# A later turn of the node rows in the sorting loop of a graph network kernel

**Profiler page.** How to read it: one execution, slowest core, us unless ns; L and a number is a source line. 1 busy time by engine, 2 the same in 40 slices (tenths; PEclk the granted TensorE clock), 3 DMA queues, 4 the chain that set the end, 5 groups by cost and what they waited for, 6 DMA issues and landing times. The chain is left out here.

```text
span 5629.9 us, 116145 instructions
## 1 busy us (share of the span) xinstructions
PE 4200.9 (75%) x23535; PEld 2799.0 (50%) x23536; DVE 4173.9 (74%) x9359; ACT 3147.9 (56%) x12311; POOL 3910.0 (69%) x3918
## 2 busy tenths in 40 slices
PE   1444444437988888888888887777777769999998
PEld 1333333326777777777777662332333224544454
DVE  6677777766877777777777666777777659888888
ACT  3111111115766666666667556666666648778777
POOL 2777777776766666666667337777777748878777
PEclk9677777777999999999999759999999979989988
DMA  8333333333322223322224123333333450000000
GB/s 294 124 121 109 119 112 116 117 90 97 94 84 87 83 82 85 87 83 82 88 81 88 28 76 106 104 107 107 107 107 107 101 44 5 5 4 5 5 4 5
DMA packets 272811, 471.56 MB, mean 84 GB/s; under 512 B 94695, under 2 KB 177754, under 8 KB 272298
## 3 DMA queue, kind: packets, MB, share of 16 engines
q0 software_dynamic: 115840, 243.64, 16.8%
q1 hardware_dynamic: 144454, 187.72, 11.4%
q10 hardware_dynamic: 12004, 34.83, 1.5%
HBM read 373.68 MB, written 92.28 MB: 83 GB/s over the span
## 5 line engine op out<-in xcount | busy, mean ns | idle before, releaser
L1061 POOL DMA_INDIRECT e_u<-u_table,e_rec x928 | 973.3, 1049 | 574.8 <-DVE e_v L1248 301.1
L1715 PE MATMUL m_p_q<-m_q,m_onehot 128*128 128x512 f32 x1856 | 906.3, 637 | 313.3 <-DVE mix_sum L1760 226.8
L1656 POOL DMA_INDIRECT m_q<-x_table,m_rec x928 | 899.0, 969 | 300.9 <-issue 268.7
L702 POOL DMA_INDIRECT records<-b_stage,b_islot x832 | 859.1, 1033 | 322.3 <-issue 205.8
L1760 DVE TENSOR_TENSOR mix_sum<-mix_sum,m_p_q 128x512 f32 x928 | 636.0, 685 | 207.1 <-DVE mix_sum L1760 110.3
L1715 PEld LDWEIGHTS m_p_q<-m_q,m_onehot 128*128 128x128 f32 x1856 | 358.0, 202 | 860.9 <-issue 859.1
L2034 ACT ACTIVATE f_prod<-f_p_u,f_agg 128x64 f32<-128x64 f32 x3136 | 681.6, 382 | 167.1 <-PE f_p_u L1945 153.3
L725 ACT COPY b_stage<-b_features 128x256 f32<-128x256 f32 x208 | 84.2, 405 | 969.6 <-DMA records<-b_stage,b_islot 913.5
L1200 ACT ACTIVATE e_h_t<-e_p_turn,gb 128x512 f32<-128x512 f32 x464 | 335.4, 773 | 385.2 <-PE e_p_turn L1107 382.8
L1124 PE MATMUL e_p_v<-w,e_h_t 128*128 x3712 | 525.8, 300 | 0.0
L1672 ACT ACTIVATE m_q<-m_q,m_rec 128x160 f32<-128x160 f32 x928 | 320.7, 416 | 349.2 <-DMA m_q<-x_table,m_rec 348.6
(11 more groups left out here) (307 smaller groups left out, 9610.3 us busy)
## 6 DMA issues: line engine op xcount, KB each, us to landing
b_line_b<-edge_lines SPq DMA_DIRECT2D x52, 1024.0 KB
records<-b_pad_rec ACTq DMA_DIRECT2D x1, 33408.0 KB, 107.2
e_rec<-records SPq DMA_DIRECT2D x58, 576.0 KB, 3.9
m_rec<-records SPq DMA_DIRECT2D x58, 576.0 KB, 4.1
b_features<-in_edge_attr_dram SPq DMA_DIRECT2D x207, 128.0 KB
e_u<-u_table,e_rec POOLq DMA_INDIRECT x928
m_q<-x_table,m_rec POOLq DMA_INDIRECT x928
records<-b_stage,b_islot POOLq DMA_INDIRECT x832, 2.4
```

Of the source, the lines that this page charges most:

```text
L702: nc.gpsimd.indirect_dma_start(dram["rec"], bass.IndirectOffsetOnAxis(ap=islot[0:rows, r, j:j + 1], axis=0), stage[0:rows, r, j, :], None) ...
L1061: nc.gpsimd.indirect_dma_start(u[:, r, j, :], None, dram["u"], bass.IndirectOffsetOnAxis(ap=index[:, q, j, R_COL:R_COL + 1], axis=0)).then ...
L1656: nc.gpsimd.indirect_dma_start(q[:, r, j, 0:QROW], None, dram["x1"], bass.IndirectOffsetOnAxis(ap=index[:, g, j, R_COL:R_COL + 1], axis=0))\
L1715: nc.tensor.matmul(p_q[s.slot(SUMS) * T + j][:, :], onehot[:, s.slot(SUMS), j, :], q[:, r, j, Q_X:QEND], start=True, stop=True).then_inc(s ...
```

**Old kernel.**

| what | value |
|---|---|
| time, median of 3 | 5625.42 us (5602.29 to 5642.58) |
| the profiled execution | 5631.61 us, span 5629.9 us |
| granted TensorE clock, mean | 0.873 |
| sorting loop, first to last scatter | 152.4 to 1263.9 us |
| busy in the 500 us from 1000 us on, with the loop's end | PE 305.84, DVE 351.07, ACT 191.80, POOL 367.96 us |
| busy in 100 us of the loop (900 to 1000 us) | PE 48.52, PEld 36.68, DVE 71.82, ACT 16.97, POOL 77.14 us |

**Task.**

```python
edge_index = jnp.stack([src, dst])          # row, col
concat = jnp.concatenate([xn[col], xn[row]], axis=-1)
logits = leaky_relu(concat @ w_att + b_att, 0.01)
flow_in = jnp.concatenate([xn[col], edge_attr], axis=-1)
# per direction (row < col, row > col):
attn = masked_softmax(logits, mask)         # over all edges of the direction
h = attn * flow_in
h = block(h, w1, b1, g1, be1)               # relu(layer_norm(h @ w1 + b1))
...
x = layernorm(x + first_layer(...))
x = layernorm(x + second_layer(...))
```

**Change tried.** On ScalarE the tails of a chunk (the four copies into the staging ring) run at a lag of two steps in place of one and last in the step; the copy of the transposed rows moves from lag 1 to lag 3, the copy of the products from lag 4 to lag 6. On TensorE the transpose moves from lag 0 to 2, the products from 2 and 3 to 4 and 5. The store of the table moves from lag 5 to 7. TensorE and ScalarE have 24 steps written out ahead of their loops in place of the least number that the lags ask for.

```diff
-def pipeline(eng, total, unroll, stages):
+def pipeline(eng, total, unroll, stages, lead=0):
 
 
     most = max(lag for lag, _ in stages)
-    lead = -(-(most + unroll) // unroll) * unroll
+    lead = max(lead, -(-(most + unroll) // unroll) * unroll)
     trips = (total - lead) // unroll
...
-                pipeline(sp, CHUNKS, 8, [(0, load_line), (1, load_features), (5, store_u)])
+                pipeline(sp, CHUNKS, 8, [(0, load_line), (1, load_features), (7, store_u)])
...
-                pipeline(act, CHUNKS, 8, [(1, tails), (0, stage_x), (1, copy_xt), (4, copy_u)])
+                pipeline(act, CHUNKS, 8, [(0, stage_x), (3, copy_xt), (6, copy_u), (2, tails)], 24)
...
-                pipeline(pe, CHUNKS, 8, [(1, look_up), (0, turn_x), (2, lambda s: make_u(s, 0)), (3, lambda s: make_u(s, 1)),
-                                         (2, fold), (1, rank)])
+                pipeline(pe, CHUNKS, 8, [(1, look_up), (2, turn_x), (4, lambda s: make_u(s, 0)), (5, lambda s: make_u(s, 1)),
+                                         (2, fold), (1, rank)], 24)
```

**Predicted.** The prediction took GpSimd's scatters to bound the sorting loop, so removing TensorE's wait gains nothing; about 45 of 55 us of stretched scatters stay, giving 5625 - 10 = 5615 us, range 5570 to 5660.

**After the run.** Change in run time: +1.0%.

The changed kernel took 5689.84 us in the median of 17 runs, the kernel before 5632.72 us beside it: a ratio of 1.0101, 95% interval 1.0076 to 1.0127. That is about 57 us (43 to 72 us) slower. The profiled execution took 5678.33 us, its span 5676.6 us, the mean granted clock 0.868 against 0.873.

A forecast was written before the change was run, and what follows sets the result against it.

The forecast's parts named there:

- GpSimd bounds the loop: Sorting loop: GpSimd's 832 scatters set its length, back to back about 1057 of 1112 us, not the engines whose order changes.
- TensorE's wait of 318 us: Sorting loop: 41 waits for staged node rows, 318.4 us, would be removed, but none of it lies on GpSimd's path.
- put down to issue: Sorting loop: the idle time ahead of each scatter is never over 0.3 us and comes from issue, not data.
- waiting for landed scatters: Sorting loop: VectorE will wait for scatters instead, once TensorE's wait is gone; no size given.
- about 45 of the 55 us: Sorting loop: of the 55 us by which scatters run longer than 1.27 us, about 45 us stay.
- the estimate of phases: Sorting loop: where VectorE's small operations would then fall against the scatters, from which about 45 of 55 us stay.
- The strongest way to slower: Sorting loop: one scatter per chunk stretched 0.5 us, 104 us instead of 55, about 5675 us; over 1% slower: chance 0.08.
- the longer written-out lead: Steps written out ahead of the TensorE and ScalarE loops: the longer unrolled lead costs next to nothing.
- The range of 5570 to 5660 us: Whole kernel: range around the predicted 5615 us; 5570 us if all 55 us of longer scatters were gone.

**Why the prediction was right or wrong.**

The main cause of the measured outcome is two losses of about equal size. First, GpSimd's scatters, which set the sorting loop, were held up more by VectorE's short integer operations: 77.8 us of holds (the time by which scatters run over the undisturbed 0.967 us) in place of 55.3 us, by which the loop grew from 1111.5 to 1134.1 us, 22.6 us. Second, the 24 written-out steps on TensorE and ScalarE, in place of 16, cost 27 us (15 to 38 us) with nothing else changed (ratio 1.0048). The sum of about 50 us lies in the interval of the measured loss, 43 to 72 us. The second loss is the less certain in size: in the five kernels tried with these steps, what they lost beyond their longer loops was 34 us (the changed kernel), 31 us (the same with the integer rank moved from SBUF to PSUM), 27 us (the steps alone), 16 us (the changed kernel with ScalarE's tails first again) and 12 us (the changed kernel with VectorE's mask moved), each uncertain by 12 to 18 us to either side.

*That GpSimd bounds the loop, and that TensorE's wait of 318 us lies off its path:* right. The wait went, the idle time ahead of each scatter stayed at 0.3 us, and no time came of it. (Not all of that idle time is put down to issue, as the prediction had it: 113 waits of the kernel before, in the stretch from 200 to 1060 us, are put down to VectorE's slots. They too are 0.3 us at the longest.) VectorE took to waiting for landed scatters, as foreseen: 215 us in the stretch from 200 to 1060 us, in which TensorE had waited 318 us.

*That about 45 of the 55 us by which scatters run over 1.27 us would stay:* wrong, and the first step that failed. They became 77.8 us. The mechanism behind the term was right: a scatter is held when VectorE's short operations meet it. What the estimate of phases had wrong was how they meet. In both kernels every scatter that the splitting of the rank (two operations of 0.17 us) met 0.45 to 0.95 us after its start was held. The change raised such scatters from 148 to 185 and those at the costly end, held by near 0.48 us, from 22 to 78. The strongest way to slower, one scatter of each chunk held by 0.5 us, 104 us in all, was the right direction: the new order went about half the way from 55 to 104 us.

That it is the splitting of the rank was shown by moving other work in the changed kernel: with VectorE's mask put between cast and limit on one side and the splitting on the other, scatters that met cast and limit kept 0.97 us, those that met the splitting were held by about 0.6 us, the holds came to 83.2 us and the loop to 1139.6 us. Across all nine kernels traced, the loop less the holds was 1056 to 1057 us. That sum comes out as long as GpSimd waits for nothing else; what the kernels add is that the holds change with VectorE's order alone, and the loop with them. Why the new order makes more of these meetings is argued, not shown: before, VectorE's long pause of every four chunks stood ahead of its product; after, it stands between splitting and placing, so that the round falls otherwise against the 1.27 us beat of the scatters. With ScalarE's tails put back to the first place the pause moved again, and the loop took 1120.5 us, 9.0 us over the kernel before. So of the 22.6 us some 14 came with the later tails and 9 with the rest of the reordering.

*That the longer written-out lead costs next to nothing:* wrong, and the second step that failed; it is the term of 27 us. The prediction put it at nothing without a row for it. Its cost is not in the loop (1111.9 us with the steps written out alone, 1111.5 us before). Part of it goes with a lower granted clock of TensorE: the runs with the steps alone had 0.8695 in the mean, those of the kernel before beside them 0.8712, and by an estimate from how the times of either kernel's runs follow their clocks that is about 7 of the 22 us between the two means; 15 us (11 to 20 us) remain at equal clock. On their own TensorE's steps cost 0.17% (-0.13 to 0.46) and ScalarE's 0.26% (0.04 to 0.48); at equal clock, by the same estimate, 12 us and 7 us.

So the loss belongs to the longer code, but where it falls and by what way stays open. The first edge phase, whose code is the same, took 1840.0 to 1848.9 us in the five kernels with both engines' steps written out, and 1833.0 to 1833.1 us in the kernel before, in the same with the rank moved to PSUM, and with TensorE's steps alone. With ScalarE's alone it took 1820.2 us. These are single traces, with a granted clock in the phase of 0.94 to 0.95 in the five and 0.94 to 0.96 in the four, and they don't show that the phase bears the loss: the trace with the steps alone is no longer in sum than that of the kernel before (spans of 5625.0 and 5629.9 us), and in the kernel before with the rank moved to PSUM, where no steps were added, 4379.9 us lie behind the last scatter's start against 4366.0 us before. The issue waits that rose in the phase did not account for the loss when one engine's steps were tried alone. Of code fetch the Trainium skill says, in "Runtime: NRT & Kernel Launch", section Instruction fetch mechanics, that a taken branch to a page outside the two that are held stalls for a fetch; no run here shows the fetches.

*The range of 5570 to 5660 us* was built on the holds alone, so the second loss had no place in it; either loss alone would have ended just inside (at about 5655 and 5660 us from the 5632.72 us measured before).

**What to carry to other kernels.**

A wait of 300 us on one engine is worth nothing while the engine that sets the loop shows no idle time but its own issue; look then at the length of that engine's instructions, not at the waits of the others. If its median and mean length differ (0.967 and 1.033 us here), find what runs beside the long ones: a reordering elsewhere changes that sum, up as easily as down, and the loop follows it. Price the code that a change writes out by a kernel with that alone, since here it cost 27 us outside the loop that it belongs to. Where single traces of one kernel differ by as much as the loss looked for, go by the times of many runs, and hold them against the granted clocks that are listed with them.

**What the runs showed of the hardware.**

Two VectorE operations on 128x4 integers, 0.17 us each, lengthen an indirect DMA of GpSimd by 0.27 to 0.50 us when they start 0.45 to 0.95 us after it, without exception in the kernels before and after (148 of 148, 185 of 185). Those 48 scatters of the kernel before that the first of them met 0.25 to 0.30 us after their start were not held, nor those that ended while the mask (0.96 us, two SBUF inputs) or the product ran. With the mask moved to directly ahead of the two operations, the hold was 0.3 to 0.8 us, mostly about 0.6 us, and scatters met at 0.25 to 0.45 us were held as well (12 of 12). Shorter holds, of 0.2 us, came with the comparison that builds the one-hot selectors (L831, 0.48 us) where it began 0.1 to 0.2 us ahead of a scatter: 23 of 23 before, 24 of 24 after.

The Trainium skill, "SBUF — State Buffer", section Who interferes with whom, says that VectorE in a 2-port mode and GpSimd exclude each other for a whole instruction; that an operand in PSUM keeps VectorE out of such a mode stands in "VectorE: DVE Perf Modes", section Why PSUM operands drop a tier. If the holds came from such a mode of the two operations that read the rank, they should have gone when the rank was moved from SBUF to PSUM. They did not (55.0 us against 55.3), so the measurement decides, and what the two operations and GpSimd contend for stays open.
